# Local attention and FFN on one core: shorter lags for turning and weighing, projection at step 20, FFN from step 23

## The chip, the cores and the metric

The kernel runs on one core of a Trainium2 chip. The metric is the device time of one execution, in microseconds (us); lower is better. Before the change the median of three runs is 1386.71 us.

## The reference

```python
x = L0_attn_x                                  # 8 blocks of 512 tokens, 256 features, fp32
x = _layernorm(x + attention(x, Wqkv, Wout))   # 16 heads of 16, rotary q and k
#   each token sees itself and the 127 tokens before it
x = _layernorm(x + ffn(x, ...))
#   h = silu(x @ w1 * s1) * (x @ w2 * s2)      256 -> 1024
#   h = gelu(h @ h1 * sh1); h = gelu(h @ h2 * sh2)      1024 -> 1024 -> 1024
#   out = h @ w3 * s3                          1024 -> 256
```

Everything is fp32. The kernel splits most matmul operands into a high and a low part and does three matmuls (high by high, low by high, high by low) for one product.

## The kernel before

**Steps.** The work is cut into numbered steps T. Each of the 8 blocks of 512 tokens has 16 attention steps: 4 groups of 4 heads, each with 4 tiles of 128 queries. Attention step T works on tile `T % 4`; the steps of block b are T = 16b to 16b+15. Every engine has its own loop over T and its own in-order list of work, tied to the others by semaphores alone. So "step T" is reached on each engine at its own time.

**One attention step.** TensorE computes the scores (four matmuls, L596). ScalarE copies half of them (`copy_scores`, L807), VectorE merges the other half in by the mask and takes the row minimum (`merge`, L979 or L984, then `low`, L988). TensorE's next scores wait for this merge. One step later ScalarE takes the exponentials and row sums (`exponentials(T-1)`, L817). Two steps later VectorE inverts the sums (`inverse(T-2)`, L1008, the first thing in its step) and GpSimd scales the probabilities (`normalise(T-2)`, L1269). Then TensorE transposes them (`prob_transpose`, L610, "turn"), VectorE masks them into `probT` (`masks`, L998 and L1000; only one of the two where the tile number is 0), and TensorE multiplies them with v (`weigh_behind`, L623). `LAG_NORM`, `LAG_TURN` and `LAG_WEIGH` are how many steps behind the scores normalising, turning and weighing come. The probabilities of a step lie in one of three buffers.

**Work beside it.** One PSUM bank, `ps_misc`, serves in turn the q/k projections of the next block (A and B, each for two halves, L522), its v projection (V, two halves, L531), the output projection (P, two halves, L542) and the transposes of the normalised block for the FFN (N, two halves, L580). The step of each is in a table; `EARLY` names those that come ahead of the FFN pieces of their step, the rest come after them. For q/k/v of a block its transposed input is split in advance: VectorE `x_top` (L1069), GpSimd `x_bottom` (L1231), at the end of their step `SPLIT_X`.

**FFN.** From step `FFN_AT` on TensorE does three FFN pieces of six matmuls (L686) in each step, behind the attention work of the step; 16 steps make one block (f = 0 to 15 below), so there are 128 such steps. In f = 0, 1, 3 and 4 ScalarE takes a tanh of two banks each (`gate_tanh`, L839) and VectorE multiplies (`swish`, L1055) at the end of their steps. The first FFN piece of a block waits for both halves of `bx_lo` (L1049), which follow N. In block 0 GpSimd also makes the low parts of the FFN weights (`weight_bottom`, L1242). The last two layers (L760, L746) run for all blocks after the steps.

**Start.** The q and k of block 0 are written to DRAM (L335, L342, L343) and read back in another layout (`load_qk`, L354) ahead of the first scores.

Of the kernel before, what the change touches and what calls it, by code (L numbers as in the profile page):

```python
# [14 lines left out]
P = 128  # L15
NB = 8
# [35 lines left out]
EARLY = (("P", 1), ("N", 1))  # L52
LAG_NORM, LAG_TURN, LAG_WEIGH = 2, 3, 4
# [4 lines left out]
FFN_AT = 24  # L58
# [81 lines left out]
def build(nc, x, xT, wqkv, wout, wffn, wh2, w3, s1, s2, sh1, sh2, s3, cos, sin, lower, upper, bias, ident, out):  # L140
    x_v = x.rearrange("(b t p) d -> b p t d", b=NB, t=NT)
    out_v = out.rearrange("(b t p) d -> b p t d", b=NB, t=NT)
    with ExitStack() as ctx:
# [167 lines left out]

        block = ctx.enter_context(nc.Block())

        @block.sync
        def _(sp):
# [11 lines left out]
            def store_high(b, hf):  # L327

                n = 2 * b + hf
                sp.wait_ge(qk_high, n + 1)  # L330
                if b > 0:
                    for g in range(4 * (b - 1) + 2 * hf, 4 * (b - 1) + 2 * hf + 2):
                        sp.wait_ge(qk_in[g % NQK], 64 * (g // NQK + 1))
# [81 lines left out]

            store_high(0, 0)
            store_low(0, 0)
            load_qk(0, 0)
# [19 lines left out]
            for T in range(STEP_END):  # L438
# [27 lines left out]
                b = att_block(T, SPLIT_X - 1)  # L466
# [45 lines left out]
        def _(pe):  # L512
# [49 lines left out]
            def misc(kind, b, n):  # L562

                no = MISC_NO[kind, b, n]
                misc_free(no)
                if kind in "AB":
                    pe.wait_ge(xT_ready, b + 1)
                    for kc in range(KD):
                        mm = project_qk(ps_misc, n, kind == "B", kc)
                elif kind == "V":  # L570
                    for kc in range(KD):
                        mm = project_v(ps_misc, n, kc)
                elif kind == "P":
                    for i in range(2):
                        pe.wait_ge(att_in[i], 32 * KD * (b + 1))
                    mm = project_out(n)
                else:
                    pe.wait_ge(x1_ready, 2 * b + 2)
                    for t in range(NT):
                        mm = pe.transpose(ps_misc[:, t * P:(t + 1) * P], x_s[:, t, n * P:(n + 1) * P], ident_s[:, :])  # L580
                mm.then_inc(misc_done, 1)

            def scores(T):
# [4 lines left out]
                if i == 0:  # L588
                    pe.wait_ge(qk_in[g % NQK], 64 * (g // NQK + 1))
# [197 lines left out]
        def _(act):  # L787
# [84 lines left out]
            act.activation(wq_hi[:, 0], wq_f[:, 0], ACT.Copy).then_inc(wattn_hi, 1)  # L872
            act.wait_ge(wattn_in[1], 16)
            act.activation(wq_hi[:, 1], wq_f[:, 1], ACT.Copy).then_inc(wattn_hi, 1)
            qk_top(0, 0)
            for pair in range(2):
                act.wait_ge(first_done, 5 + pair)
                stage_v(0, pair, ps_first["V", pair])
            act.wait_ge(const_set, 3)

            for T in range(STEP_END):
                f = (T - FFN_AT) % STEPS
                b = ffn_block(T, f)
                for n in range(2):
# [4 lines left out]
                a = att_block(T, TURN_STEP[0] + 1)  # L889
                if a is not None:  # L890
                    bx_top(a, 0)
                if T < STEPS * NB and T % NT:
                    copy_scores(T)
# [5 lines left out]
                a = att_block(T, TURN_STEP[1])  # L899
                if a is not None:  # L900
                    bx_top(a, 1)
# [54 lines left out]
        def _(dve):  # L956
# [120 lines left out]
            x_top(0)  # L1077
# [28 lines left out]
            for T in range(STEP_END):  # L1106
# [19 lines left out]
                if T == FIRST_ROPE[1]:  # L1126
                    dve.wait_ge(first_done, 4)
                    rope_second(ps_first["B", 1])
                a = att_block(T, PROJ_STEP[0] + 1)
                if a is not None:  # L1130
                    residual(a, 0)
                a = att_block(T, TURN_STEP[0] + 1)
# [6 lines left out]
                a = att_block(T, PROJ_STEP[1])  # L1139
                if a is not None:  # L1140
                    residual(a, 1)
                    normed(x_s, meanvar, 0, a, rstd_ready, x1_ready)
                a = att_block(T, PROJ_STEP[1] + 1)
                if a is not None:
                    normed(x_s, meanvar, 1, a, rstd_ready, x1_ready)
                a = att_block(T, TURN_STEP[1])
                if a is not None:
                    bx_low(a, 1)
# [4 lines left out]
                if b is not None:  # L1153
                    for m in GATE_LATE.get(f, ()):
                        gating(b, m)
                    for m in SILU_STEP.get(f, ()):
                        swish(b, m)
                if T == 1:
# [52 lines left out]
        def _(pool):  # L1211
# [70 lines left out]
            for T in range(STEP_END):  # L1282
# [10 lines left out]
                a = att_block(T, PROJ_STEP[0] + 1)  # L1293
# [88 lines left out]
```

## Time and profile before

| | before |
|---|---|
| median of 3 runs (lowest, highest) | 1386.71 us (1385.35, 1389.08) |
| profiled execution: own time, span | 1382.75 us, 1381.0 us |
| TensorE busy | 1310.3 us, 95% |
| VectorE, ScalarE, GpSimd busy | 678.7, 610.1, 401.1 us |
| mean granted TensorE clock | 0.971 of 2.4 GHz |

A busy share says how long an engine had an instruction running. The rows in the section below are of this one profiled execution; times count from the start of its span.

### The profile page before, as it was taken

Reading aid. Unit: us, or ns where it says so; the run is one execution under the profiler, and the core shown is the slowest. Engines: PE = TensorE matmul, PEld = TensorE weight load, DVE = VectorE, ACT = ScalarE, POOL = GpSimd, SP = SyncE. Lnnn points to the kernel's source line nnn. Section 1 sums busy time; section 2 is a strip of 40 time slices with the busy share of each in tenths; the row PEclk is TensorE's granted clock in tenths of the full one; section 3 lists DMA queues with packets and bytes.
Section 4 is the critical chain, followed back from the end, with each engine's and each line's share of the span. In section 5 each row is a group of like instructions: output and inputs, shape, how many; then the busy total and the mean of one; then the engine's idle time right before and its main releaser. Section 6 shows DMA issues by size and latency. Waiting matters only on the chain.

```text
span 1381.0 us, 21077 instructions
## 1 busy us (share of the span) xinstructions
PE 1310.3 (95%) x7332; PEld 1029.6 (75%) x7332; DVE 678.7 (49%) x1359; ACT 610.1 (44%) x1772; POOL 401.1 (29%) x459
## 2 busy tenths in 40 slices
PE   5767999999999999999999998999999999999997
PEld 3435667777777777777777777888888888888886
DVE  3766755765765765765765753412323223233222
ACT  1754644644643543553554642433333333333321
POOL 1653674452452452352352330400101011011000
PEclk7767999999999999999999999999999999999999
DMA  6773499587587588578579648562122121121110
GB/s 175 225 188 66 138 300 315 183 254 243 184 237 259 183 229 275 183 212 290 177 207 326 208 162 289 199 242 85 41 67 69 39 70 47 61 69 44 41 32 16
DMA packets 89882, 228.82 MB, mean 166 GB/s; under 512 B 11056, under 2 KB 19888, under 8 KB 89648
## 3 DMA queue, kind: packets, MB, share of 16 engines
q1 hardware_dynamic: 89776, 227.47, 52.6%
q8 instruction: 59, 0.97, 0.3%
q14 instruction: 47, 0.39, 0.1%
HBM read 156.12 MB, written 62.91 MB: 159 GB/s over the span
## 4 chain that ended last, share of the span: by engine, by line
PE 87%; DVE 4%; issue 2%; ACT 2%; DMA 2%; POOL 2%; SPq 1%; DVEq 0%; ACTq 0%; POOLq 0%
PE bank L686 36%; PE bank L760 25%; PE bank L746 7%; PE bank L610 5%; PE bank L596 4%; PE bank L623 3%; PE bank L522 3%; PE bank L542 2%; PE bank L531 1%; ACT prob L817 1%; DMA qk_d<-rope_q 1%; PE bank L580 1%; PE bank L693 1%; DVE head_lo L1014 0%; DVE merged_s L984 0%
## 5 line engine op out<-in xcount | busy, mean ns | idle before, releaser
L1269 POOL TENSOR_TENSOR prob<-prob,inv 128x512 f32<-128x512 f32 x128 | 133.1, 1041 | 286.8 <-DVE inv L1008 286.8
L686 PE MATMUL bank<-h_hi,ring_hi 128*128 128x512 f32 x512 | 206.9, 404 | 2.2 <-POOL ring_lo L1242 2.2
L760 PE MATMUL bank<-h_hi,wh_hi 128*128 128x512 f32 (+1 forms) x520 | 201.4, 387 | 0.0
L760 PE MATMUL bank<-h_lo,wh_hi 128*128 128x512 f32 (+1 forms) x520 | 201.3, 387 | 0.0
L760 PE MATMUL bank<-h_hi,wh_lo 128*128 128x512 f32 (+1 forms) x520 | 200.6, 386 | 0.0
L686 PE MATMUL bank<-h_lo,ring_hi 128*128 128x512 f32 x512 | 200.6, 392 | 0.0
L686 PE MATMUL bank<-h_hi,ring_lo 128*128 128x512 f32 x512 | 200.3, 391 | 0.0
L817 ACT ACTIVATE prob<-merged_s,low 128x128 f32<-128x128 f32 x512 | 198.7, 399 | 2.5 <-DVE low L988 2.5
L1192 DVE TENSOR_TENSOR h_lo<-h_s,h_hi 128x512 fp32r<-128x512 f32 x63 | 43.7, 693 | 287.5 <-ACT h_hi L943 287.5
L998 DVE COPY_PREDICATED probT<-lower_s,bank 128x512 f32<-128x512 uint8 x128 | 93.9, 733 | 152.6 <-PE bank L610 152.6
L939 ACT ACTIVATE h_s<-bank,sh_s 128x512 f32<-128x512 f32 x63 | 43.5, 690 | 275.7 <-PE bank L760 275.7
L807 ACT ACTIVATE merged_s<-bank 128x256 f32<-128x256 f32 x192 | 63.0, 381 | 226.8 <-PE bank L596 226.7
L1252 POOL TENSOR_SCALAR vareps<-cmeanvar 128x2 f32<-128x2 f32 x16 | 3.5, 217 | 445.8 <-DVE cmeanvar L1035 445.1
L686 PEld LDWEIGHTS bank<-h_hi,ring_hi 128*128 128x128 f32 x512 | 96.5, 188 | 34.6 <-issue 13.9
L760 PEld LDWEIGHTS bank<-h_hi,wh_lo 128*128 128x128 f32 x520 | 97.7, 188 | 20.2
L686 PEld LDWEIGHTS bank<-h_hi,ring_lo 128*128 128x128 f32 x512 | 96.5, 189 | 21.0
L760 PEld LDWEIGHTS bank<-h_hi,wh_hi 128*128 128x128 f32 x520 | 97.9, 188 | 18.0
L686 PE MATMUL bank<-bx_hi,ring_hi 128*128 128x512 f32 x256 | 105.0, 410 | 6.2 <-DVE silu_s L1055 6.2
L760 PEld LDWEIGHTS bank<-h_lo,wh_hi 128*128 128x128 f32 x520 | 97.9, 188 | 17.3
L686 PEld LDWEIGHTS bank<-h_lo,ring_hi 128*128 128x128 f32 x512 | 96.7, 189 | 18.2
L1236 POOL TENSOR_TENSOR h_lo<-h_s,h_hi 128x512 fp32r<-128x512 f32 x64 | 82.1, 1293 | 82.9 <-ACT h_hi L846 82.7
L596 PE MATMUL bank<-qk_s 48*128 48x256 f32 x512 | 72.6, 348 | 32.7 <-DMA qk_s<-qk_d 13.6
(116 smaller groups left out, 2543.5 us busy)
## 6 DMA issues: line engine op xcount, KB each, us to landing
ring_hi<-w_hi_d SPq DMA_DIRECT2D x84, 512.0 KB, 5.0
ring_lo<-w_lo_d SPq DMA_DIRECT2D x84, 512.0 KB, 6.1
qk_s<-qk_d SPq DMA_DIRECT2D x128, 192.0 KB, 5.0
qk_d<-qk_hi SPq DMA_DIRECT2D x32, 512.0 KB, 6.2
h_d<-h_s SPq DMA_DIRECT2D x64, 256.0 KB, 5.5
h_in<-h_d SPq DMA_DIRECT2D x64, 256.0 KB, 2.8
qk_d<-rope_q SPq DMA_DIRECT2D x32, 256.0 KB, 5.9
ring_raw<-in_wffn SPq DMA_DIRECT2D x12, 512.0 KB, 7.6
```

The source lines that it names most:

```text
L596: mm = pe.matmul(ps_score[r][:, j * 2 * P:(j + 1) * 2 * P], src[lo:lo + PARTS, 0, j, i * P:(i + 1) * P], src[lo:lo + PARTS, 1, j, k0:k0 + ...
L610: mm = pe.transpose(ps_probT[:, c * P:(c + 1) * P], prob[T % NPROB][:, c, :], ident_s[:, :])
L686: mm = pe.matmul(acc[:, :], w, a, start=(first and n == 0), stop=(last and n == 2))
L746: mm = pe.matmul(ps_y[t // 2][:, (t % 2) * D:(t % 2 + 1) * D], a, w, start=(m == 0 and t % 2 == 0 and n == 0), stop=(m == KH - 1 and n == ...
L760: mm = pe.matmul(acc[:, tok], w, a, start=(k == 0 and n == 0), stop=(k == KH - 1 and n == 2))
L807: act.activation(merged_s[T % 2][:, r::2, :], ps_score[r][:, :].rearrange("p (h n) -> p h n", h=2)[:, :, P:2 * P], ACT.Copy).then_inc(copi ...
L817: a = act.activation(prob[T % NPROB][:, c, :], merged_s[T % 2][:, c, :], ACT.Exp, bias=low[T % 2][:, c:c + 1], scale=-1.0, accum_out=total ...
L939: act.activation(h2_s[m % 2][:], ps_ffn[m % 2][:, :], ACT.Gelu, scale=sh2_s[:, m:m + 1]).then_inc(h2_ready, 1)
L998: op = dve.copy_predicated(probT[i][:, :, 0:P], lower_s[:].unsqueeze(1).broadcast_to([P, GH, P]), turned)
L1192: dve.tensor_tensor(h2_lo[m % 2][:], h2_s[m % 2][:], h2_hi[m % 2][:].bitcast(F32), ALU.subtract).then_inc(h2_split, 1)
L1236: pool.tensor_tensor(h0_lo[:, m, :], h0_s[m % 2][:], h0_hi[:, m, :].bitcast(F32), ALU.subtract).then_inc(h0_split, 1)
L1269: pool.tensor_tensor(p[:], p[:], inv[T % 2][:].unsqueeze(2).broadcast_to([P, GH, P]), ALU.mult).then_inc(prob_ready, 1)
```

## The change

Turning comes two steps behind the scores (three before) and weighing three (four before); TensorE weighs ahead of turning in a step. VectorE merges ahead of masking. The output projection is in step 20 (halves before and after the FFN pieces), its transposes in step 22, and the FFN starts at step 23. The projections for the next block are mostly a step or two earlier, the split of its input one step later. The first group's q and k go straight from SBUF to SBUF in 24 small DMAs, half issued by SyncE and half by ScalarE, while block 0 still stores to DRAM for the other groups. The split of the first input moves from VectorE to ScalarE.

```diff
-QK_A = (7 - 16, 13 - 16)
-QK_B = (8 - 16, 14 - 16)
-V_STEP = (3 - 16, 5 - 16)
-HEAD_STEP = (7, 11, 15, 19)
-PROJ_STEP = (20, 21)
-TURN_STEP = (22, 23)
+QK_A = (5 - 16, 13 - 16)
+QK_B = (7 - 16, 14 - 16)
+V_STEP = (2 - 16, 3 - 16)
+HEAD_STEP = (6, 10, 14, 18)
+PROJ_STEP = (20, 20)
+TURN_STEP = (22, 22)
-SPLIT_X = 16 - 32
+SPLIT_X = 17 - 32
-EARLY = (("P", 1), ("N", 1))
-LAG_NORM, LAG_TURN, LAG_WEIGH = 2, 3, 4
+EARLY = (("P", 0), ("N", 0))
+LAG_NORM, LAG_TURN, LAG_WEIGH = 2, 2, 3
-FFN_AT = 24
+FFN_AT = 23
+        def first_group_high(eng, r):
+            for j in range(2):
+                at = HALF * (r + 2 * j)
+                lo = SLOT * r
+                q, k = qk_hi[at:at + HALF].bitcast(F32), qk_hi[64 + at:64 + at + HALF].bitcast(F32)
+                eng.dma_start(qk_s[0][lo:lo + 16, 0, j].bitcast(F32), q).then_inc(qk_in[0], 16)
+                eng.dma_start(qk_s[0][lo + 16:lo + 32, 0, j].bitcast(F32), q).then_inc(qk_in[0], 16)
+                eng.dma_start(qk_s[0][lo:lo + 16, 1, j].bitcast(F32), k).then_inc(qk_in[0], 16)
+                eng.dma_start(qk_s[0][lo + 32:lo + 48, 1, j].bitcast(F32), k).then_inc(qk_in[0], 16)
+        def first_group_low(eng, r):
+            for j in range(2):
+                at = HALF * (r + 2 * j)
+                lo = SLOT * r
+                eng.dma_start(qk_s[0][lo + 32:lo + 48, 0, j].bitcast(F32), rope_q[at:at + HALF]).then_inc(qk_in[0], 16)
+                eng.dma_start(qk_s[0][lo + 16:lo + 32, 1, j].bitcast(F32),
+                              rope_q[64 + at:64 + at + HALF]).then_inc(qk_in[0], 16)
+            sp.wait_ge(qk_high, 1)
+            first_group_high(sp, 0)
+            sp.wait_ge(qk_low, 1)
+            first_group_low(sp, 0)
             store_high(0, 0)
             store_low(0, 0)
-            load_qk(0, 0)
@@ TensorE, step T
                 if T < STEPS * NB:
                     scores(T)
+                if LAG_WEIGH <= T < STEPS * NB + LAG_WEIGH:
+                    weigh_behind(T - LAG_WEIGH)
                 if LAG_TURN <= T < STEPS * NB + LAG_TURN:
                     prob_transpose(T - LAG_TURN)
-                if LAG_WEIGH <= T < STEPS * NB + LAG_WEIGH:
-                    weigh_behind(T - LAG_WEIGH)
@@ VectorE, step T
+                if T < STEPS * NB:
+                    merge(T)
+                if LAG_TURN <= T < STEPS * NB + LAG_TURN:
+                    masks(T - LAG_TURN)
-                if LAG_TURN <= T < STEPS * NB + LAG_TURN:
-                    masks(T - LAG_TURN)
-                if T < STEPS * NB:
-                    merge(T)
```

On TensorE, at FFN step f = 2 of block 1 (step 42 before, 41 after), before the change; the names are the scores' input `qk_s`, the probabilities `prob` and the masked `probT`:

```order
L686 MATMUL bank<-bx_hi,ring_lo_71 128x512
L596 MATMUL bank<-qk_s_96 128x256 x4
L610 MATMUL bank<-ident_s,prob_102 128x128 x4
L623 MATMUL bank<-probT_106,v_s_98 32x256 x4
L686 MATMUL bank<-bx_hi,ring_hi_69 128x512
```

The same place after the change:

```order
L624 MATMUL bank<-qk_s_96 128x256 x4
L651 MATMUL bank<-probT_106,v_s_98 32x256 x4
L638 MATMUL bank<-ident_s,prob_102 128x128 x4
L714 MATMUL bank<-bx_hi,ring_hi_69 128x512
L714 MATMUL bank<-bx_lo,ring_hi_69 128x512
```

Relative to the FFN the same probabilities are turned in the same FFN step, but the scores are those of step 41 where they were those of step 42: the turn is two steps behind its scores, and weighing stands ahead of it.

On VectorE, the end of f = 1 and the whole of f = 2 of block 1, before; `silu_s` is swish, `h_s` gating, `inv` the inverse that normalising waits for:

```order
L1055 SCALAR_TENSOR_TENSOR silu_s_79<-silu_s_79,bank 128x512
L1055 SCALAR_TENSOR_TENSOR silu_s_80<-silu_s_80,bank 128x512
L1008 RECIPROCAL inv_113<-total_111 128x4
L998 COPY_PREDICATED probT_108<-lower_s,bank 128x4x128
L1000 COPY_PREDICATED probT_107<-upper_s,bank 128x4x128
L984 COPY_PREDICATED merged_s_100<-take_s,bank 128x2x128 x2
L988 TENSOR_REDUCE low_109<-merged_s_100 128x4
L1063 SCALAR_TENSOR_TENSOR h_s_81<-bank,s_half,silu_s_79 128x512
```

And after:

```order
L1089 SCALAR_TENSOR_TENSOR silu_s_79<-silu_s_79,bank 128x512
L1089 SCALAR_TENSOR_TENSOR silu_s_80<-silu_s_80,bank 128x512
L1042 RECIPROCAL inv_114<-total_112 128x4
L1018 COPY_PREDICATED merged_s_101<-take_s,bank 128x2x128 x2
L1022 TENSOR_REDUCE low_110<-merged_s_101 128x4
L1032 COPY_PREDICATED probT_108<-lower_s,bank 128x4x128
L1034 COPY_PREDICATED probT_107<-upper_s,bank 128x4x128
L1097 SCALAR_TENSOR_TENSOR h_s_81<-bank,s_half,silu_s_79 128x512
```

The merge has moved ahead of the masks. The inverse still stands behind both swishes of f = 1, but what it inverts is now turned in the same step and not in the next one.

On SyncE, the start before:

```order
L335 DMA qk_d<-qk_hi 64x2x1024 x2
L342 DMA qk_d<-rope_q 64x1024
L343 DMA qk_d<-rope_q 64x1024
L354 DMA qk_s_95<-qk_d 48x2x512 x4
L420 DMA xT_raw<-in_xT 128x1024
L354 DMA qk_s_96<-qk_d 48x2x512 x4
```

And after, from the last of the twelve small DMAs on:

```order
L333 DMA qk_s_95<-rope_q 16x1x512
L359 DMA qk_d<-qk_hi 64x2x1024 x2
L366 DMA qk_d<-rope_q 64x1024
L367 DMA qk_d<-rope_q 64x1024
L447 DMA xT_raw<-in_xT 128x1024
L378 DMA qk_s_96<-qk_d 48x2x512 x4
```

The first group no longer goes through DRAM, and the stores and the load of block 1's input now stand behind the small DMAs.

## Rows read from the trace of the kernel before

**Rows 1.** Windows by stage: length, busy of PE, PEld, DVE, ACT, POOL, granted clock, DMA

```profile
31.48:138.87 107.39, 74.52 (x450) 48.82 (x451) 76.18 (x167) 61.02 (x246) 53.34 (x49) 0.72 0.61 160
354.38:459.64 105.26, 104.50 (x627) 78.56 (x626) 66.18 (x137) 52.04 (x186) 42.36 (x43) 1.00 0.73 225
```

**Rows 2.** TensorE's waits in 0 to 140 us: total, times, longest

```profile
PE bank L596 <- DVE merged_s L984: 12.9, 8, 3.1
PE bank L596 <- DVE merged_s L979: 6.1, 4, 1.8
```

**Rows 3.** Timeline of the start: start, busy, engine, line, what, idle before

```profile
16.59 1.33 SPq L335 DMA_DIRECT2D qk_d<-qk_hi  x2
...
25.01 1.76 SPq L354 DMA_DIRECT2D qk_s<-qk_d  x4
26.82 0.43 SPq L420 DMA_DIRECT2D xT_raw<-in_xT  x1
...
31.48 0.80 PE L596 MATMUL bank<-qk_s 48*128 48x256 f32 x4 [13.59 <-DMA qk_s<-qk_d]
```

**Rows 4.** The block input's loads, over the whole span

```profile
DMA to landing us min/median/max: 3.9/4.4/6.1
```

**Rows 5.** The chain that ended last: start, length, what

```profile
112.89 2.99 DMA attT_lo<-head_lo
```

**Rows 6.** TensorE's timeline: scores of steps 10 and 11, no FFN beside them

```profile
66.64 0.83 PE L596 MATMUL bank<-qk_s 48*128 48x256 f32 x4 [1.90 <-DVE merged_s L984]
...
69.92 1.12 PE L596 MATMUL bank<-qk_s 48*128 48x256 f32 x4 [0.85 <-DVE merged_s L984]
```

**Rows 7.** Timelines of all engines, f = 2 of FFN block 2 (step 58)

```profile
366.75 0.50 PE L596 MATMUL bank<-qk_s 48*128 48x256 f32 x4
367.18 0.66 PE L610 MATMUL bank<-ident_s,prob 128*128 128x128 f32 x4
367.77 0.64 PE L623 MATMUL bank<-probT,v_s 128*32 128x256 f32 x8
...
366.86 0.69 ACT L839 ACTIVATE silu_s<-bank,s_half 128x512 f32<-128x512 f32 x1 [0.67 <-PE bank L686]
...
367.57 0.69 DVE L1055 SCALAR_TENSOR_TENSOR silu_s<-silu_s,bank 128x512 f32<-128x512 f32 x1 [0.67 <-ACT silu_s L839]
368.18 0.17 DVE L1008 RECIPROCAL inv<-total 128x4 f32<-128x4 f32 x1
...
368.43 1.04 POOL L1269 TENSOR_TENSOR prob<-prob,inv 128x512 f32<-128x512 f32 x1 [2.28 <-DVE inv L1008]
```

**Rows 8.** Timelines of TensorE and GpSimd, f = 5 of the same block

```profile
386.00 0.64 PE L623 MATMUL bank<-probT,v_s 128*32 128x256 f32 x8
...
385.30 1.04 POOL L1269 TENSOR_TENSOR prob<-prob,inv 128x512 f32<-128x512 f32 x1 [2.49 <-DVE inv L1008]
```

**Rows 9.** Timelines around the split of a block's input

```profile
416.62 0.50 PE L596 MATMUL bank<-qk_s 48*128 48x256 f32 x4
...
410.38 2.38 POOL L1231 TENSOR_TENSOR xT_lo<-xT_raw,xT_hi 128x1024 fp32r<-128x1024 f32 x1 [0.63 <-DVE xT_hi L1069]
```

**Rows 10.** Timelines behind the first half of N

```profile
346.50 0.50 PE L596 MATMUL bank<-qk_s 48*128 48x256 f32 x4
...
347.24 0.69 DVE L1049 TENSOR_TENSOR bx_lo<-bank,bx_hi 128x512 fp32r<-128x512 f32 x1 [2.39 <-ACT bx_hi L833]
```

**Rows 11.** TensorE's waits in 745 to 870 us

```profile
PE bank L542 <- DVE x_s L1023: 2.1, 1, 2.1
PE bank L580 <- DVE bx_lo L1049: 1.4, 1, 1.4
PE bank L580 <- DVE x_s L1042: 1.0, 1, 1.0
```

**Rows 12.** Windows around TensorE's waits of 2.1 and 2.2 us, columns as rows 1

```profile
842.00:858.00 16.00, 13.77 (x73) 11.49 (x71) 7.03 (x16) 2.65 (x4) 3.43 (x12) 1.00 0.73 263
190.00:200.00 10.00, 7.83 (x31) 5.77 (x29) 4.16 (x7) 5.45 (x13) 8.03 (x4) 0.83 0.93 281
```

More of the change, by code:

```diff
@@ L465, in _ @@
                         load_qk(b, hg)
-                b = att_block(T, SPLIT_X - 1)
+                b = att_block(T, SPLIT_X - 2)
                 if b is not None and b >= 2:
@@ L570, in misc @@
                 elif kind == "V":
+                    pe.wait_ge(xT_ready, b + 1)
                     for kc in range(KD):
@@ L588, in scores @@
                 if i == 0:
-                    pe.wait_ge(qk_in[g % NQK], 64 * (g // NQK + 1))
+                    pe.wait_ge(qk_in[g % NQK], qk_count(g))
                 k0 = max(i - 1, 0) * P
@@ L872, in _ @@
             act.activation(wq_hi[:, 0], wq_f[:, 0], ACT.Copy).then_inc(wattn_hi, 1)
+            act.wait_ge(xT_in, 16)
+            act.activation(xT_hi[:], xT_raw[:], ACT.Copy).then_inc(xT_hi_ready, 1)
             act.wait_ge(wattn_in[1], 16)
@@ L875, in _ @@
             qk_top(0, 0)
+            act.wait_ge(qk_high, 1)
+            first_group_high(act, 1)
+            act.wait_ge(qk_low, 1)
+            first_group_low(act, 1)
             for pair in range(2):
@@ L883, in _ @@
                 b = ffn_block(T, f)
+                a = att_block(T, TURN_STEP[1] + 1)
+                if a is not None:
+                    bx_top(a, 1)
+                if T < STEPS * NB and T % NT:
+                    copy_scores(T)
                 for n in range(2):
@@ L888, in _ @@
                         stage_v(a, n, ps_misc)
[L889 to L893, printed above, removed]
                 if 1 <= T < STEPS * NB + 1:
@@ L898, in _ @@
                         h0_top(b, m)
-                a = att_block(T, TURN_STEP[1])
+                a = att_block(T, TURN_STEP[0])
                 if a is not None:
-                    bx_top(a, 1)
+                    bx_top(a, 0)
                 for hg in range(NG):
@@ L1128, in _ @@
                     rope_second(ps_first["B", 1])
+                a = att_block(T, PROJ_STEP[1] + 1)
+                if a is not None:
+                    residual(a, 1)
+                a = att_block(T, TURN_STEP[1] + 1)
+                if a is not None:
+                    bx_low(a, 1)
+                if T < STEPS * NB:
+                    merge(T)
+                if LAG_TURN <= T < STEPS * NB + LAG_TURN:
+                    masks(T - LAG_TURN)
+                a = att_block(T, PROJ_STEP[0])
+                if a is not None:
+                    residual(a, 0)
                 a = att_block(T, PROJ_STEP[0] + 1)
                 if a is not None:
-                    residual(a, 0)
-                a = att_block(T, TURN_STEP[0] + 1)
+                    normed(x_s, meanvar, 0, a, rstd_ready, x1_ready)
+                a = att_block(T, TURN_STEP[0])
                 if a is not None:
                     bx_low(a, 0)
-                if LAG_TURN <= T < STEPS * NB + LAG_TURN:
-                    masks(T - LAG_TURN)
-                if T < STEPS * NB:
-                    merge(T)
[L1139 to L1148, printed above, removed]
                 for hg in range(NG):
@@ L1157, in _ @@
                         swish(b, m)
+                a = att_block(T, PROJ_STEP[1] + 1)
+                if a is not None:
+                    normed(x_s, meanvar, 1, a, rstd_ready, x1_ready)
                 if T == 1:
@@ L1292, in _ @@
                     rotate(0, 1)
-                a = att_block(T, PROJ_STEP[0] + 1)
+                a = att_block(T, PROJ_STEP[0])
                 if a is not None:
```

5 lines of the change are left out of this document (3 added, 2 removed).

## The prediction

> **What bounds the kernel.** I read the granted clock and the busy shares by stage first, then TensorE's waits stage by stage, then the timelines of all engines around one FFN block. Two stages differ. In the 24 attention steps ahead of the FFN TensorE is busy 74.5 of 107.4 us at a clock of 0.72 [rows 1]: there the chain between the engines sets the time, and a mean step takes 107.39 / 24 = 4.48 us. From the first FFN piece on, an FFN block takes 105.26 us, of which TensorE is busy 104.5 at full clock [rows 1]. There nothing but TensorE's own list counts, and the reader is to see that this stage has no idle time to win back: a change can only add waits. So the question is whether what the change wins ahead of the FFN is more than what shorter lags cost in the seven FFN blocks that still have attention beside them.
>
> **The start.** Before, the first scores come at 31.48, after 13.59 us of idle time; their q and k went through DRAM from 16.59 on [rows 3]. Now 12 DMAs stand in each of two queues. SyncE's issue of four took 1.76 us [rows 3], so 0.44 each and 5.3 for twelve: the last is issued at 21.5. For its landing I take 2.99 us from the nearest DMA from SBUF to SBUF [rows 5], which gives 24.5, with a semaphore and issue 24.8: 6.7 us earlier. ScalarE's issue does not occur in this trace; from 0.3 to 0.8 us each the start would lie between 23 and 30.
> The Trainium skill (DMA: Bandwidth & Descriptors, Anatomy of one DMA) puts one DMA at about 2.0 us plus bytes over 436 GB/s, measured on GpSimd's path. For 32 KB that is 2.1 us, an estimate that would put the first scores at 23.9; the row above is dearer, and the sum goes by the row.
>
> **What takes it back.** Block 1's input was issued at 26.82 [rows 3]. Now it stands behind the twelve DMAs and the four stores (16.6 + 5.3 + about 5.5 = 27.4), and lands 4.4 to 5 us later [rows 4], at about 32.3. VectorE waits for it at the end of step 1, which step 1 now reaches at about 29.5. Then 0.7 us of VectorE, 2.4 of GpSimd [rows 9] and 1.04 of normalising [rows 7] stand ahead of the first turn, which now is in step 2 and not in step 3: it comes at about 37. The new V projection in step 2 follows (2.6 us at half clock). Step 3 starts at about 40.6 instead of step 0 + 7.3 = 32.1 at the old pace: 8.5 lost, of which 2.6 is a projection done early. So 5.9 of the 6.7 us are gone again.
>
> **The other steps ahead of the FFN.** Merging before masking takes the masks out of the loop from scores to scores, and 19.0 us of TensorE's waits name this merge [rows 2]. But the turn two steps behind closes another loop: turn (0.66 us), two masks (1.4), inverse (0.17), normalise (1.04), each behind the other with 0.3 between them, 3.5 us at full clock [rows 7]. Steps 10 to 11 took 3.28 us [rows 6]. And each GpSimd work of 2.4 us (weights, q/k, input) [rows 9] now stands directly ahead of a turn. I take the mean step as unchanged, 4.48. FFN step 23 then starts at 24.8 + 23 x 4.48 + 5.9 = 133.7 where step 24 started at 138.87: **-5.2**. Bounds: 0 (every GpSimd work stalls a turn) and -30 (below).
>
> **One more step beside the FFN.** Attention step 23 now runs behind the first pieces: scores 0.43, turn 0.59, weighing 0.6 [rows 7]: **+1.6**.
>
> **The lag of two beside the FFN, f = 2.** Here is the largest term. The last piece of f = 1 ends where the scores of f = 2 start, 366.75. Its tanh runs 366.86 to 367.55, its swish from 367.57, and only behind it stands VectorE's inverse, 368.18; normalising runs 368.43 to 369.47 [rows 7]. Before, these probabilities were turned a step later, so 1.04 us of GpSimd and all this cost nothing. Now the turn of f = 2 waits for them. It could start behind scores and weighing, at 366.75 + 0.43 + 0.59 = 367.77. It starts at 369.51: 1.74 us. The chain hangs on TensorE's own last piece, so no earlier work of another engine can shorten it. What is queued behind: all pieces of the step. It occurs in FFN blocks 0 to 6: 7 x 1.74 = **+12.2**.
>
> **The same at f = 5.** Normalising ends at 386.34, the turn could start at 386.00 [rows 8]: 0.35 x 7 = **+2.4**; 0 if VectorE's new order is a little quicker.
>
> **FFN start.** N's second half now ends right ahead of f = 0. Its copy and subtraction landed 1.43 us after the step's scores started (347.24 + 0.69 against 346.50) [rows 10]; scores and turn, with no weighing in that step, cover 1.02: 0.4 x 7, and 1.4 in block 7 where nothing covers it: **+4.2**.
>
> **Input split.** GpSimd's 2.38 us [rows 9] now comes at the end of step 1. VectorE's work of that step ends some 4.3 us behind its scores (merge by 2.3, masks 1.4, split 0.7), so the input is ready at 417.5 on the old clock of events and the next normalising at 418.55; the turn of step 2 could start at 417.85 (416.62 + 1.23) [rows 9]. 0.7 x 5 blocks = **+3.5**.
>
> **Weights of block 0.** GpSimd makes nine low parts in FFN block 0, each ahead of a normalising. Most overlap the waits above; I take **+2.0**, between 0 and 6.
>
> **The end of attention.** TensorE's waits of 2.1, 1.4 and 1.0 us in block 7 [rows 11] come from halves of P and N that stand back to back; they are apart now: **-4.5**.
>
> Sum: -5.2 + 1.6 + 12.2 + 2.4 + 4.2 + 3.5 + 2.0 - 4.5 = +16.2, so 1382.75 + 16.2 = 1399.0 for an execution like the profiled one. The median of the runs shown lies 4.0 above that one; carried over, **1403 us**, 1.2% slower. A difference under 0.3% (4.2 us) is about what a measurement of this kernel can't tell from none.
>
> **Rivals.**
> *The steps ahead of the FFN shrink as the new order promises* (it ends faster). If the merge was the only brake, the 19.0 us [rows 2] go, the start keeps its 6.7 and one step of 4.5 is saved: -30.2 instead of -5.2. 1403 - 25 = 1378. For it: those waits are the largest in this stage. Against: the loop of 3.5 us and the late input. It decides from the point where the first FFN step starts before 133.7 - 16.2 - 4.2 = 113.3 us. Chance 0.13.
> *The turn doesn't wait beside the FFN*, because the other engines run ahead more than I read. Then 12.2 + 2.4 + 4.2 + 3.5 = 22.3 fall away: 1381. Against it stands that the chain of f = 2 starts at TensorE's own piece. Chance 0.07; that only about half falls away (1387 to 1392), 0.10.
> *The clock falls behind each new wait.* After one wait of 2.2 us the granted clock was 0.83 over 10 us (1.7 us lost), after another of 2.1 us it stayed at 1.00 [rows 12]. If each wait at f = 2 did as the first: + 7 x 1.7 = 12: 1415. Chance 0.13.
> *The stage ahead of the FFN wins nothing*, each GpSimd work stalling a turn: +5.2, and +4 in block 0: 1412. Chance 0.15.
> My own forecast, 1394 to 1410, has 0.42. Together: faster 0.18, same 0.12, slower 0.70; the range 1380 to 1415 leaves 0.2 out.
>
> **What the profile would show.** First scores near 24.8; step 3 near 40; first FFN piece near 134.6. In each block a wait of TensorE's turn for normalising, 1.7 us, in the step behind the third and fourth tanh, named as a wait for GpSimd's `prob`, and an FFN block of about 108.4 us instead of 105.26. Waits of the first FFN piece for `bx_lo` of 0.4 us. Wrong it would be if the blocks stay at 105.3, or if the first FFN piece comes before 125.

## The result and the profile after

The changed kernel takes 1418.1 us (median of four runs, 1415.83 to 1422.56) beside 1387.44 for the kernel before (four runs, 1385.35 to 1389.08). The ratio is 1.0227, with a 95% interval from 1.0202 to 1.0252: 2.3% slower. The profiled execution took 1417.32 us, its span 1415.5 us, at a mean granted clock of 0.961 (before: 1382.75, 1381.0 and 0.971). The direction was forecast; the size was not: 1403 was predicted, and 1418 lies above the range.

The busy times on the page of after:

```profile
PE 1306.1 (92%) x7332; PEld 1032.4 (73%) x7332; DVE 676.2 (48%) x1358; ACT 607.7 (43%) x1773; POOL 400.1 (28%) x459
```

TensorE did not become slower at its work: it is busy 1306.1 us, 4.2 us less than before. It waits longer. Where the 34.5 us of span went is read from the starts of the FFN blocks. A block's stage runs from its step f = 0 to that of the next; these are differences between two timelines, one execution of each kernel.

| stage | before | after | change | forecast |
|---|---|---|---|---|
| to the first FFN step | 138.87 | 140.78 | +1.9 | -5.2 |
| FFN block 0 | 110.24 | 115.97 | +5.7 | +5.2 |
| blocks 1, 2, 3, each | 105.26 | 107.44 | +2.2 | +3.2 |
| block 4 | 105.27 | 109.00 | +3.7 | +3.2 |
| block 5 | 102.19 | 112.59 | +10.4 | +2.5 |
| from block 6 to the end | 608.65 | 614.83 | +6.2 | +1.0 |

The same windows as in [rows 1], of after: the stage from the first scores to the FFN, FFN block 2, and two short stretches of blocks 4 and 5. Columns: length, busy of PE, PEld, DVE, ACT, POOL, granted clock, DMA share, GB/s.

```profile
28.38:140.78 112.40, 73.69 (x446) 47.51 (x447) 76.97 (x164) 56.72 (x227) 51.39 (x47) 0.65 0.65 169
364.20:471.62 107.42, 102.72 (x625) 78.30 (x624) 66.31 (x137) 51.47 (x186) 42.30 (x43) 1.00 0.72 221
592.00:602.00 10.00, 8.29 (x54) 6.06 (x54) 5.16 (x11) 4.71 (x15) 5.70 (x4) 0.83 0.25 93
760.00:800.00 40.00, 33.94 (x206) 26.68 (x205) 21.59 (x47) 15.86 (x57) 9.27 (x18) 0.91 0.73 215
```

In block 2 two numbers moved against each other. TensorE is busy 102.7 us where it was 104.5 [rows 1], so its own work became 1.8 us shorter; and it is idle 4.7 us where it was 0.8.

**Ahead of the FFN.** The timeline of SyncE's queue and of TensorE at the start, of after:

```profile
25.29 0.69 SPq L333 DMA_DIRECT2D qk_s<-rope_q  x1
...
27.56 1.98 SPq L366 DMA_DIRECT2D qk_d<-rope_q  x1
29.58 2.19 SPq L367 DMA_DIRECT2D qk_d<-rope_q  x1
31.81 0.71 SPq L447 DMA_DIRECT2D xT_raw<-in_xT  x1
...
28.38 0.80 PE L624 MATMUL bank<-qk_s 48*128 48x256 f32 x4 [10.01 <-DMA qk_s<-rope_q]
...
42.06 1.12 PE L638 MATMUL bank<-ident_s,prob 128*128 128x128 f32 x4 [3.95 <-POOL prob L1304]
```

Each small DMA but the first (0.89) holds SyncE's queue for 0.68 to 0.70 us and not for 0.44. The twelve take from 17.07 to 25.98, 8.9 us where 5.3 were forecast, and the load of block 1's input is issued at 31.81 (26.82 in [rows 3]). The first scores come at 28.38, 3.1 us earlier than before and 3.6 later than forecast. The last small DMA on ScalarE's queue is issued from 25.56 to 26.28; from the start of this issue to the first scores are 2.8 us, from its end 2.1. The 2.99 us of [rows 5], which the sum went by, also count from the start of an issue, so they were about right. The Trainium skill (DMA: Bandwidth & Descriptors, Anatomy of one DMA), whose fit for GpSimd's path is about 2.0 us plus bytes over 436 GB/s, gave the estimate of 2.1 us; this trace agrees with it only if the 0.72 us that the queue is held are left out.

TensorE's waits in 0 to 140 us of after, to be held against [rows 2]:

```profile
PE bank L638 <- POOL prob L1304: 20.1, 10, 4.0
PE bank L651 <- DVE probT L1034: 6.6, 8, 1.2
PE bank L624 <- DMA qk_s<-rope_q: 10.0, 1, 10.0
PE bank L624 <- DVE merged_s L1018: 6.1, 1, 6.1
PE bank L624 <- DVE merged_s L1013: 0.6, 1, 0.6
```

The 19.0 us of waits for the merge shrank to 6.7, as the new order of VectorE promises. In their place stand 20.1 us in ten waits of the turn for the normalised probabilities (before 3.2 us in three) and 6.6 us in eight waits of weighing for the masks, of which before had none.

**Beside the FFN.** TensorE's waits in FFN block 2 of after:

```profile
PE bank L638 <- POOL prob L1304: 3.3, 3, 1.7
PE bank L714 <- DVE silu_s L1089: 1.0, 1, 1.0
PE bank L714 <- DVE bx_lo L1083: 0.4, 1, 0.4
```

And the timelines of all engines at its f = 2, the place of [rows 7]:

```profile
377.04 0.50 PE L624 MATMUL bank<-qk_s 48*128 48x256 f32 x4
377.48 0.64 PE L651 MATMUL bank<-probT,v_s 128*32 128x256 f32 x8
379.83 0.66 PE L638 MATMUL bank<-ident_s,prob 128*128 128x128 f32 x4 [1.71 <-POOL prob L1304]
...
377.15 0.69 ACT L867 ACTIVATE silu_s<-bank,s_half 128x512 f32<-128x512 f32 x1 [0.67 <-PE bank L714]
...
377.88 0.69 DVE L1089 SCALAR_TENSOR_TENSOR silu_s<-silu_s,bank 128x512 f32<-128x512 f32 x1 [0.67 <-ACT silu_s L867]
378.48 0.17 DVE L1042 RECIPROCAL inv<-total 128x4 f32<-128x4 f32 x1
...
378.73 1.04 POOL L1304 TENSOR_TENSOR prob<-prob,inv 128x512 f32<-128x512 f32 x1 [2.12 <-DVE inv L1042]
```

This is the forecast chain, link by link: last piece, tanh, swish, inverse, normalise, turn. The wait was forecast at 1.74 us and is 1.71. The two other waits of the turn are at 398.69 (f = 5, 0.73) and at 436.47 (behind GpSimd's part of the input split, 0.87).

**Block 5.** Its waits of the turn come to 8.5 us, in four, and one of them is 4.82 us long. The chain of work that released it, from the view of the chain that ended last: start, length, what.

```profile
763.05 0.70 DVE head_lo L1048
...
766.24 0.61 SPq L433
...
766.89 6.27 DMA wh_raw<-in_wh
...
773.18 1.07 ACT wh_hi L962
...
774.27 0.03 DVE wh_lo L1205
...
775.41 0.18 DVE inv L1042
...
775.66 1.05 POOL prob L1304
...
776.76 1.11 PE bank L638 x4
```

A load of weights of the second layer (`wh_raw`) is issued on SyncE behind moves of the attention heads that wait for `head_lo`. It lands late; ScalarE splits it; VectorE makes the low part in its in-order list, and the inverse stands behind that. With the turn three steps behind, TensorE had no wait for the turn in this block at all (its waits there came to 1.8 us, for layer norm and swish). The clock was granted at 0.91 over 760 to 800 in the windows above. The 102.19 us of before are themselves a short block 5: in two kernels below that have the same lags and the same order on TensorE, it took 105.39 and 105.66 us, with a wait of 2.7 us for the layer norm where before waited 1.0, and a granted clock of 0.98. So of the +10.4 about 3 can lie in the profile of before.

### The profile page after: what moved, and what is told of

The parts are those of the page before. It is cut to its first block, busy times and chain, and to the rows that moved or that the text cites. A ratio compares the mean times of both kernels' runs of the same rounds, so it can differ in the third digit from the quotient of the medians.

```text
span 1415.5 us, 21110 instructions
## 1 busy us (share of the span) xinstructions
PE 1306.1 (92%) x7332; PEld 1032.4 (73%) x7332; DVE 676.2 (48%) x1358; ACT 607.7 (43%) x1773; POOL 400.1 (28%) x459
## 4 chain that ended last, share of the span: by engine, by line
PE 76%; POOL 7%; ACT 5%; DVE 5%; issue 3%; DMA 2%; SPq 2%; DVEq 0%; ACTq 0%; POOLq 0%
PE bank L714 30%; PE bank L788 25%; PE bank L774 6%; PE bank L638 4%; PE bank L549 3%; POOL prob L1304 3%; PE bank L624 3%; ACT prob L845 2%; PE bank L651 2%; POOL h_lo L1271 1%; PE bank L558 1%; POOL xT_lo L1266 1%; PE bank L569 1%; DMA wh_raw<-in_wh 1%; DMA qk_d<-rope_q 1%
## 5 line engine op out<-in xcount | busy, mean ns | idle before, releaser
L638 PE MATMUL bank<-ident_s,prob 128*128 128x128 f32 x512 | 91.7, 306 | 56.4 <-POOL prob L1304 55.9
L638 PEld LDWEIGHTS bank<-ident_s,prob 128*128 128x128 f32 x512 | 58.4, 150 | 99.7 <-POOL prob L1304 77.6
L1018 DVE COPY_PREDICATED merged_s<-take_s,bank 128x256 f32<-128x256 uint8 x192 | 73.8, 437 | 102.7 <-ACT merged_s L835 102.2
L788 PEld LDWEIGHTS bank<-h_hi,wh_lo 128*128 128x128 f32 x520 | 97.7, 188 | 20.1
```

What stands on the lines that cost most here:

```text
L638: mm = pe.transpose(ps_probT[:, c * P:(c + 1) * P], prob[T % NPROB][:, c, :], ident_s[:, :])
L788: mm = pe.matmul(acc[:, tok], w, a, start=(k == 0 and n == 0), stop=(k == KH - 1 and n == 2))
L1018: dve.copy_predicated(dst, take_s[:].unsqueeze(1).broadcast_to([P, 2, P]), src).then_inc(merged, 1)
```

## The experiments

Each kernel was run beside the kernel before on the same chip; its median there was 1387.3 us for the first four, 1386.87 for the next four and 1385.42 for the last three. The theory behind them, A: the shorter lags are the cost, because the turn now hangs on a chain that begins at TensorE's own last work. Rivals: B, the new order in a step; C, the start; D, the step numbers (FFN at 23, projection in one step).

**The lags alone, in the kernel before.**

```diff
-HEAD_STEP = (7, 11, 15, 19)
+HEAD_STEP = (6, 10, 14, 18)
-LAG_NORM, LAG_TURN, LAG_WEIGH = 2, 3, 4
+LAG_NORM, LAG_TURN, LAG_WEIGH = 2, 2, 3
```

> The kernel before with only the lags of two and three (heads moved one step earlier with them); timetable, order in a step, start and the FFN's first step stay. Theory A (the turn waits for probabilities normalised in its own step): the turn, which here stands right behind the scores, waits 2.3 us at f = 2 of FFN blocks 0 to 6 and about 0.9 at f = 5, the second constants' loads near step 116 add some 10 us as they do in the changed kernel: 22 + 10, about 1415 to 1422 us. Rival (the timetable, the FFN one step earlier or the start cost it): within 4 us of before, 1383 to 1391.

Measured: 1477.87 us, ratio 1.0664 (1.0627 to 1.07), three times the cost expected. Its window ahead of the FFN and its waits there:

```profile
32.14:166.45 134.31, 83.12 (x455) 54.71 (x455) 77.85 (x169) 61.15 (x246) 53.44 (x49) 0.61 0.51 134
```
```profile
PE bank L610 <- POOL prob L1269: 32.4, 18, 6.5
```

The first FFN step comes 27.6 us later than before, and FFN blocks 1 to 3 take 112.5 to 114.1 us. So in the kernel before the lags alone cost more than the whole change, and its other parts together win back most of it. How much each of them does is not shown: the merge ahead of the masks, the weighing ahead of the turn and the new step numbers were not taken out of the changed kernel one by one.

**The inverse ahead of the late FFN work of the step before, in the changed kernel.** This takes away what is in front of normalising and leaves the lags.

```diff
@@ VectorE, step T
-                if LAG_NORM <= T < STEPS * NB + LAG_NORM:
-                    inverse(T - LAG_NORM)
...
+                if 1 <= T < STEPS * NB + 1:
+                    inverse(T - 1)      # ahead of the late swish and gating of step T
```

> The changed kernel, with VectorE's inverse of a step's sums moved from the start of the next step to ahead of the late gating and the swishes of its own. Theory A: the waits of the turn at f = 2 and f = 5 (1.7 + 0.4 us in each FFN block) and the wait of 4.8 us near 777 go, as these all come from the inverse standing behind a swish or behind wh_lo: 14 to 25 us less than the changed kernel, 1393 to 1404 us. Rival (the turn is bound by the exponentials or by GpSimd itself): under 5 us less, 1413 to 1418.

Measured: 1396.99 us, ratio 1.0074 (1.0049 to 1.0099), so 21.1 us of the 30.7 come back. Its timelines at f = 2 of block 2:

```profile
375.35 0.50 PE L624 MATMUL bank<-qk_s 48*128 48x256 f32 x4
375.78 0.64 PE L651 MATMUL bank<-probT,v_s 128*32 128x256 f32 x8
376.35 0.66 PE L638 MATMUL bank<-ident_s,prob 128*128 128x128 f32 x4
...
374.87 1.04 POOL L1304 TENSOR_TENSOR prob<-prob,inv 128x512 f32<-128x512 f32 x1
```

And around the turn of f = 5:

```profile
391.65 2.54 POOL L1271 TENSOR_TENSOR h_lo<-h_s,h_hi 128x512 fp32r<-128x512 f32 x2 [3.71 <-ACT h_hi L874]
394.16 1.04 POOL L1304 TENSOR_TENSOR prob<-prob,inv 128x512 f32<-128x512 f32 x1
...
395.25 0.66 PE L638 MATMUL bank<-ident_s,prob 128*128 128x128 f32 x4 [0.71 <-POOL prob L1304]
```

Normalising ends before the turn could start, and the wait of 1.71 us is gone; the block takes 105.75 us. Theory A holds for f = 2, but not for f = 5, where it expected the wait to go as well: there normalising stands behind two low parts of the FFN (`h_lo`, 2.54 us) in GpSimd's list, and the turn still waits 0.71 us. With one of 0.93 behind the input split and a new one of 1.16 at f = 3 the turn waits 2.8 us in the block, where it was 3.3. So the place of the inverse is about half of what the lag of two costs, and in a plain block what is left stands behind GpSimd's own list. The first FFN step stays where it was (141.28): what is lost ahead of the FFN is not the inverse behind late work.

**Weighing ahead of turning, in the kernel before.**

```diff
-                    prob_transpose(T - LAG_TURN)
-                if LAG_WEIGH <= T < STEPS * NB + LAG_WEIGH:
                     weigh_behind(T - LAG_WEIGH)
+                if LAG_TURN <= T < STEPS * NB + LAG_TURN:
+                    prob_transpose(T - LAG_TURN)
```

> The kernel before, with weighing ahead of turning on TensorE and nothing else. In the changed kernel an FFN step with weighing that waits for nothing takes 5.71 us where before it took 5.88. Theory: this 0.16 us comes from the order alone (weight loads hide better): 78 of the 104 FFN steps beside attention have weighing, so 12 us less, about 1375 us. Rival: it comes from something else of the change: no difference, 1385 to 1389.

Measured: 1386.0 us, ratio 1.0003 (0.9983 to 1.0024). Its windows ahead of the FFN and of FFN block 2:

```profile
31.50:147.79 116.29, 75.73 (x451) 50.40 (x451) 77.84 (x167) 61.16 (x246) 53.34 (x49) 0.71 0.57 151
360.15:463.43 103.28, 102.30 (x625) 78.27 (x624) 66.57 (x137) 52.00 (x186) 42.48 (x43) 1.00 0.73 230
```

The total hides two effects. An FFN block takes 103.28 us instead of 105.26, with TensorE busy 102.3 instead of 104.5: in this order the same work takes 2.0 us less. The step f = 1 of the block shows it, first of the kernel before and then of this one:

```profile
360.87 0.50 PE L596 MATMUL bank<-qk_s 48*128 48x256 f32 x4
361.30 0.66 PE L610 MATMUL bank<-ident_s,prob 128*128 128x128 f32 x4
361.89 0.64 PE L623 MATMUL bank<-probT,v_s 128*32 128x256 f32 x8
```
```profile
366.63 0.50 PE L596 MATMUL bank<-qk_s 48*128 48x256 f32 x4
367.07 0.64 PE L623 MATMUL bank<-probT,v_s 128*32 128x256 f32 x8
367.64 0.66 PE L610 MATMUL bank<-ident_s,prob 128*128 128x128 f32 x4
...
372.35 0.50 PE L596 MATMUL bank<-qk_s 48*128 48x256 f32 x4
```

From scores to the next scores, which before stand at 366.75 [rows 7], that is 5.88 us against 5.72, with the same matmuls and no wait in either. Twelve of a block's 16 steps weigh: 12 x 0.16 = 2. Ahead of the FFN the order costs 8.9 us (147.79 against 138.87): there TensorE waits 3.6 us longer for the merge, 2.8 for the rotary work (`rope_q`) and 2.0 for the heads, and 2.5 less for the normalised probabilities. The new order is thus a gain that the prediction did not have, in the FFN blocks alone.

**The new start alone, in the kernel before.** The 24 small DMAs and their stores behind them, as in the diff of the change; VectorE still splits the first input.

> The kernel before, with only the new start (24 small DMAs, SBUF to SBUF, for the first group; VectorE still splits the first input). Theory: the first scores come 3 us earlier, and block 1's input some 3 us later holds step 1 on VectorE, so nothing is left: 1385 to 1390 us. Rival: the 3 us stay: 1383 to 1385.

Measured: 1390.18 us, ratio 1.0011 (0.9993 to 1.0028). The first scores come at 27.75 instead of 31.48, but the first FFN step at 142.97 instead of 138.87, and nothing of the 3.7 us reaches the end.

**The old lags in the changed kernel.**

```diff
-HEAD_STEP = (6, 10, 14, 18)
+HEAD_STEP = (7, 11, 15, 19)
-LAG_NORM, LAG_TURN, LAG_WEIGH = 2, 2, 3
+LAG_NORM, LAG_TURN, LAG_WEIGH = 2, 3, 4
```

> The changed kernel with the old lags of three and four (heads moved one step later with them); its start, its orders in a step, its timetable and the FFN from step 23 stay. Theory A (the turn's waits for probabilities of its own step cost it): those waits go everywhere, an FFN block takes about 103.5 us, and the whole is 1375 to 1388 us. Rival (the timetable, with P and N halves close together and the FFN a step earlier, costs as much as the lags): 1400 to 1415.

Measured: 1376.5 us, ratio 0.993 (0.9903 to 0.9956): 41.6 us under the changed kernel, and faster than the kernel before. The scores of the step in which its first FFN piece runs and that piece, its window of FFN block 2, and its waits in block 2:

```profile
135.45 0.79 PE L624 MATMUL bank<-qk_s 48*128 48x256 f32 x4
...
138.37 0.78 PE L714 MATMUL bank<-bx_hi,ring_hi 128*128 128x512 f32 x1
```
```profile
349.88:453.08 103.20, 102.44 (x626) 78.29 (x626) 66.08 (x137) 51.56 (x186) 42.35 (x43) 1.00 0.74 230
```
```profile
PE bank L714 <- DVE silu_s L1089: 0.7, 1, 0.7
```

No wait of the turn is left beside the FFN, and the granted clock over 760 to 800 is 1.00. The rivals B, C and D, which all stay in this kernel, together cost nothing against the kernel before. Its first FFN step starts at 135.45 and the step after it at 144.62, so inside the changed kernel the shorter lags cost 5.3 us up to there (140.78). The old lags move one turn and one weighing behind this point, 1.2 us at full clock and some 2.2 at half; the rest of the 5.3 is what the short lags make it wait. That is far less than the 20.1 us for which the turn waited, since other waits come in their place with the old lags: 4.1 us more for the merge, 4.6 for the masks, 4.0 for GpSimd's part of the input split and 3.7 for the heads. The short lags cost 4.9 us in FFN block 0, 4.2 in a plain block (107.4 against 103.2), 5.7 in block 4 and 11.4 in block 5: block 6 starts at 760.74 here and at 800.67 with the short lags.

**Weighing first only from the first FFN step on, in the kernel before.**

```diff
+                turn = LAG_TURN <= T < STEPS * NB + LAG_TURN
+                if turn and T < FFN_AT:
+                    prob_transpose(T - LAG_TURN)
                 if LAG_WEIGH <= T < STEPS * NB + LAG_WEIGH:
                     weigh_behind(T - LAG_WEIGH)
+                if turn and T >= FFN_AT:
+                    prob_transpose(T - LAG_TURN)
```

> The kernel before, with weighing ahead of turning from step 24 on only. With it at all steps an FFN block took 103.3 us instead of 105.26, but the first FFN step came 8.9 us later. Theory: the order pays beside the FFN and costs ahead of it; here only the gain is left, 6.5 blocks of 2.0 us: 1373 to 1377 us. Rival: no difference again, 1385 to 1389.

Measured: 1378.41 us, ratio 0.9937 (0.9916 to 0.9957), 8.5 us under before and a little less than expected. A plain block takes 103.3 us: that the order pays 2.0 us per FFN block is shown a second time. The first FFN step comes at 141.08 and not at 138.87, though both kernels have the same work ahead of it. So this point alone moves by some 2 us from one profile to another, and smaller differences in it say nothing.

**The second layer's weights one step earlier, in the changed kernel.**

```diff
-                if T in WH2_STEP:
-                    load_wh2(WH2_STEP.index(T))
+                if T + 1 in WH2_STEP:
+                    load_wh2(WH2_STEP.index(T + 1))
```

> The changed kernel, with the loads of the second FFN layer's weights issued one step earlier on SyncE, and nothing else. Theory: the 4.8 us wait near 777 is the DMA of these weights, which ScalarE and VectorE wait for ahead of the inverse; with it go the half clock behind it and some smaller waits: 6 to 12 us less than the changed kernel, 1406 to 1412. Rival (the wait comes from the lag alone, whatever the load): 1415 to 1419.

Measured: 1413.19 us, ratio 1.0195 (1.0154 to 1.0235). That is 4.9 us under the changed kernel (1418.1, another chip), less than the 6 to 12 expected, and the two intervals overlap, so the total alone shows no gain. The waits from 760 to 900 us, first of after, then of this kernel:

```profile
PE bank L638 <- POOL prob L1304: 10.3, 5, 4.8
```
```profile
PE bank L638 <- POOL prob L1304: 6.0, 5, 1.8
```

The wait of 4.82 us is gone, and the clock over 760 to 800 is 1.00 where it was 0.91. So the late load is the cause of that wait. Block 5 takes 105.73 us where it was 112.59: 6.9 us less, 4.3 of them waits of the turn and 2.5 TensorE's busy time at the lower clock. The total shows less mainly because blocks 2 and 3 take about 109.0 us each here and not 107.4: with the same waits, the granted clock is 0.83 over 10 us behind the wait of 1.71 in blocks 2, 3 and 4.

**All 24 small DMAs on SyncE, in the changed kernel.** ScalarE issues none. This tells whether a queue is slow because two issue at a time, or whether such a DMA costs 0.7 us whoever issues it.

> The changed kernel, with all 24 small DMAs of the start issued by SyncE. Each took 0.70 us to issue where others of SyncE took 0.44. Theory 1 (two queues issuing at once slow each other): 0.44 us each here, 24 take 10.6 us and the first scores come near 30.5. Theory 2 (the shape of these DMAs costs 0.70 us whoever issues): 24 take 16.8 us, first scores near 37. The whole time then moves by less than the start does, as before.

Measured in one execution: 1431.78 us. The last of the 24 in SyncE's queue, and the first scores:

```profile
33.63 0.68 SPq L333 DMA_DIRECT2D qk_s<-rope_q  x1
...
36.15 0.80 PE L626 MATMUL bank<-qk_s 48*128 48x256 f32 x4 [19.05 <-DMA qk_s<-rope_q]
```

The issue still takes 0.68 us with one queue alone, so the second issuer is not what makes it slow. That it is the shape (16 partitions, from SBUF to SBUF) fits, but is not the whole rule: the 512 KB load of the input, issued in 0.43 us in [rows 3] directly behind four loads of 192 KB, took 0.71 us in after directly behind the stores. The first scores come 7.8 us later, and the whole 13.7 us.

**The old lags, and turning first ahead of the FFN.** The changed kernel with lags of 3 and 4 as above, and with the order that switches from turn first to weighing first at its FFN step 23.

> The changed kernel with lags of three and four, and with turning ahead of weighing in the steps before the FFN (weighing ahead from step 23 on). With lags of three and four alone the first FFN step came at 144.6, with 10.0 us of waits of weighing for the masks ahead of it; theory: these waits go, as in the kernel before, the first FFN step comes 3 to 6 us earlier, and the whole is 1370 to 1374 us. Rival: another wait takes their place (scores for the merge): 1375 to 1378.

Measured: 1370.79 us, ratio 0.9892 (0.9865 to 0.992), 1.1% faster than before. This is the fastest kernel of the series. Its first FFN step comes at 133.03 (the 144.6 of the expectation is the step behind the first FFN step, which was at 135.45), 2.4 us earlier than with weighing first, where the kernel before paid 8.9. The 10.0 us of weighing's waits for the masks went, but the turn now waits 8.6 us for them. The medians are 5.7 us apart.

**The same with the old start.**

> The same with the old start through DRAM, ScalarE still splitting the first input. Theory: the new start's 3 us are eaten by block 1's input, which stands behind twelve DMAs of 0.69 us; without them the time is the same or up to 3 us less: 1368 to 1373 us if the kernel above takes 1371. Rival: the small DMAs win their 3 us: 3 us more than the kernel above.

Measured: 1371.07 us, ratio 0.9898 (0.9873 to 0.9924). First scores at 31.67, and the same total: the new start is worth nothing here too. Its first FFN step comes at 129.49, 3.5 us earlier than with the small DMAs, though its first scores come 3.4 later. With this kernel the first FFN steps form a ladder from before to the changed kernel:

| kernel | first FFN step | difference |
|---|---|---|
| before | 138.87 | |
| old lags, old start, weighing first only beside the FFN; the rest as changed | 129.49 | -9.4 |
| and the small DMAs | 133.03 | +3.5 |
| and weighing first ahead of the FFN too | 135.45 | +2.4 |
| and the lags of two and three: the changed kernel | 140.78 | +5.3 |

Each rung is a difference of two single profiles, and two profiles differed by 2.2 us with the same work ahead of this point, so the 2.4 says little.

**The merge ahead of the masks alone, in the kernel before.**

```diff
@@ VectorE, step T
+                if T < STEPS * NB:
+                    merge(T)
                 if LAG_TURN <= T < STEPS * NB + LAG_TURN:
                     masks(T - LAG_TURN)
-                if T < STEPS * NB:
-                    merge(T)
```

> The kernel before, with VectorE merging ahead of masking and nothing else. Theory (my rival, that the masks in the loop from scores to scores are the brake ahead of the FFN): the first FFN step comes some 10 us earlier and the whole is 1375 to 1379 us. Other theory (VectorE's own work and the turn's loop bound these steps): within 4 us of before, 1383 to 1391.

Measured: 1383.38 us, ratio 0.9982 (0.9959 to 1.0005). The first FFN step comes at 137.51, no more than 1.4 us earlier than before. The rival that gave the merge's 19.0 us of waits back to the time is refuted: with the merge moved, its waits fall to 6.4 us, and the turn waits 8.5 us for the masks instead.

## Why the prediction was wrong in size

For an execution like the profiled one the sum gave 1399.0 us; it took 1417.32. The 18.3 us between them come from these steps.

- **The steps ahead of the FFN: forecast -5.2, measured +1.9; this step failed.** By the timeline 3.6 of the 7.1 us lie in the start, 1.2 between the start and step 3 (45.43 on TensorE, not 40.6) and 2.3 between step 3 and step 23. That the last part is small is luck: by the ladder errors of both signs stand behind it. The mean step was taken as unchanged, so the shorter lags were in the sum at nothing; they cost 5.3 us. The loop of the turn was seen, but priced at full clock from a place where no other work stands between its links. In this stage the granted clock is 0.65 (0.72 before, [rows 1]), and the turn waits ten times, for 20.1 us. Weighing first was in at nothing too, and cost perhaps 2.4. Against that, the first rung gave -9.4 where the prediction had -4.5 for one step less; the merge alone gave 1.4 of it. The bound of 0 in the prediction was no bound, and its rival by which this stage wins nothing, 1412 us, came nearer than its own sum.
- **The start: forecast -0.8 in all (-6.7 and +5.9), shown about +3.5.** The issue of a small DMA was taken from DMAs of another shape, 0.44 us instead of 0.69, so the twelve took 3.6 us longer. In the two pairs of kernels that differ in the start, the old one brings the first FFN step 3.5 and 4.1 us earlier.
- **Block 1's input.** The prediction held that its late load would hold up VectorE. It landed at about 36.6 (issued at 31.81, 4.8 us to landing), 4.3 later than forecast. VectorE was held even longer, by the stores ahead of it in the queue: the rotary work of block 0's second half, in step 1, waited until 35.2 for the last store (`qk_d<-rope_q`), and only behind it and the merge came the cast of the input, at 37.90. GpSimd's part of the split and the normalising followed at 38.66 and 41.01, and the turn at 42.06 instead of about 37. So the place and the queue were right, the landing was 4.3 us too early, and the transfer that ended the wait was another.
- **The wait at f = 2: forecast 1.74, measured 1.71.** Right in size, in its chain and in its place, and shown by its removal: moving the inverse alone ends it. Of the 21.1 us that come back with this move, about 1.7 lie in each of blocks 1 to 3, and the largest part, 6.9, in block 5.
- **f = 5: forecast 0.35, measured 0.73.** Half of it was missed. The prediction took normalising where [rows 8] has it, released by the inverse; in after it stands directly behind two low parts of the FFN on GpSimd (`h_lo`, 2.54 us from 395.09), and with the inverse moved ahead it stands there still. Input split: 0.7 forecast, 0.87 measured. `bx_lo`: 0.4 and 0.4.
- **Weighing ahead of turning: not in the sum at all, worth -2.0 us per FFN block.** It is why blocks 1 to 3 cost 2.2 us each and not 3.2 or more, and it hid part of what was missed. The prediction listed what stands on TensorE in an FFN step and took the same sum in another order as the same time.
- **Block 5: forecast 2.5, measured 10.4; this step failed too.** The largest miss of the table, about 3 us of it perhaps due to a short block 5 in the profile of before. The waits rose by 8.1 us (9.9 against 1.8), 4.8 of them the wait behind the second layer's weights, and TensorE was busy 2.3 us longer at a granted clock of 0.95. The prediction counted what repeats in each block and never asked what comes once. The loads issued in a queue behind work that waits for the heads are such a thing, and the heads' steps were in the diff.
- **The clock.** In block 4 the waits are those of block 2, and the block takes 1.5 us more; the granted clock was 0.83 over 592 to 602, behind a wait of 1.71 us. After the same wait in block 2 it stayed at 1.00. The rival of the clock gave 1.7 us to each of seven such waits; in the profile of after this happened in one of the blocks 1 to 4, and around the wait of 4.82 in block 5. In the kernel with the weights loaded earlier it happened in three of the blocks 1 to 4, with the same waits. So a lower clock behind such a wait does occur, the sum had nothing for it, and how often it occurs differs from one profile to another.
- **The end of attention: forecast -4.5, came to about -2.5.** The waits of 2.1 (P's second half) and 1.4 us (N's second half) of [rows 11] went, as the prediction said. The wait of 1.0 of N's first half for the layer norm did not: in after it is 2.0 us. A wait of 1.4 us stands in block 7 again, of the first FFN piece for `bx_lo`; that one was forecast under the FFN's start. From block 6 to the end the cost is 6.2 us instead of 1.0, and waits for the turn make 4.3 of it.

The misses by the table are +7.1, +0.5, -3.1 (three blocks), +0.5, +7.9 and +5.2, together 18.1. The median of the runs shown lay 4.0 us above the profiled execution before, and lies 0.8 above it after, so the median is only 15 us above the forecast.

What stays open: why a step's same matmuls take 0.16 us less in the new order; why one wait of 1.7 us is followed by a lower clock and another is not; and which of the step numbers, the merge ahead of the masks and the split on ScalarE gave the 9.4 us of the ladder's first rung.

## What to carry to other kernels

A producer may be moved nearer to its consumer only by as much as the chain between them has to spare at its worst step, and that worst step is found by asking which link stands behind the consumer's own last work in an in-order list. If a link stands behind the wrong work, moving that one link (here the inverse) gives back a part, 21 of the 42 us that the lags cost, and the next in-order list, here GpSimd's, holds a part of the rest. An order within a step can pay in the stage that one engine bounds and cost in the stage that the chain bounds, so it can be switched between them: the changed kernel with the old lags and weighing first only beside the FFN is 1.1% faster than the kernel before. And slack that looks unused in the blocks that repeat is used by what happens once, such as a load that stands behind waiting work in a queue.

## What the hardware showed that was not expected

- Issuing a DMA of 16 partitions and 32 KB from SBUF to SBUF held its queue 0.68 to 0.70 us on SyncE behind the first one (0.89), alone or beside ScalarE's queue (0.68 to 0.72 us there, the first 1.29), where DMAs of 48 and 128 partitions took 0.44 and 0.43 [rows 3]. The load of 128 partitions took 0.71 directly behind the stores. A 256 KB store to DRAM from 64 partitions held the queue 1.98 and 2.19 us at the start of after, but its median over the whole run is 0.6 us: the same instruction does not hold the queue for the same time.
- The same matmuls take TensorE 2.0 us less in a block when the weighing stands between scores and turn and not directly ahead of the FFN's: busy 102.3 against 104.5 us, the block 103.28 against 105.26.
- Scores that came 3.7 and 3.4 us earlier gained nothing at the end in two pairs of kernels. In both the first FFN step came later with them, by 4.1 and 3.5 us, as the stores and the next input's load stand behind the small DMAs.
